# Adding expert rows by accumulating scatters instead of two result copies

**Profile.** How to read it: one execution, slowest core, us unless ns; L and a number is a source line. 1 busy time by engine, 2 the same in 40 slices (tenths; PEclk the granted TensorE clock), 3 DMA queues, 4 the chain that set the end, 5 groups by cost and what they waited for, 6 DMA issues and landing times.

```text
span 515.8 us, 14884 instructions
## 1 busy us (share of the span) xinstructions
PE 418.1 (81%) x6165; PEld 332.8 (65%) x6177; DVE 326.5 (63%) x1040; ACT 206.6 (40%) x491; POOL 126.0 (24%) x145
## 2 busy tenths in 40 slices
PE   4988998979969886799999999984955999978200
PEld 1766876868758575477777777753623999968200
DVE  5655755756767665567898989887895234223144
ACT  3854644545433424255665665522110242422001
POOL 2091000000030000000000000133037777777741
PEclk9989999999998998899999999998567899998755
DMA  6680000000000000000000000001101253431152
GB/s 183 190 247 4 3 4 4 4 4 4 4 3 4 4 4 2 1 1 1 2 1 2 0 0 0 0 1 42 41 1 46 51 133 93 135 95 52 51 163 82
DMA packets 27273, 21.42 MB, mean 42 GB/s; under 512 B 3014, under 2 KB 23628, under 8 KB 27212
## 3 DMA queue, kind: packets, MB, share of 16 engines
q1 hardware_dynamic: 24076, 15.29, 10.4%
q0 software_dynamic: 2560, 5.25, 3.8%
q10 hardware_dynamic: 576, 0.00, 0.1%
HBM read 13.71 MB, written 6.82 MB: 40 GB/s over the span
## 4 chain that ended last, share of the span: by engine, by line
PE 54%; POOL 16%; DVE 13%; issue 10%; ACT 3%; DMA 2%; SPq 1%; ACTq 0%; DVEq 0%; POOLq 0%
POOL pool_x L438 8%; POOL results L449 7%; PE ps L569 6%; PE ps L726 5%; PE ps L499 5%; PE ps L727 5%; PE ps L557 5%; PE ps L542 4%; PE ps L500 4%; PE ps L501 4%; PE ps L697 4%; PE ps L708 3%; PE ps L764 1%; DVE hot_lo L1251 1%; PE ps L725 1%
## 5 line engine op out<-in xcount | busy, mean ns | idle before, releaser
L1550 ACT ACTIVATE hT<-ps 128x640 f32<-128x640 f32 x32 | 22.6, 705 | 76.4 <-PE ps L501 76.1
L438 POOL DMA_INDIRECT pool_x<-x_rows,t_src x40 | 40.3, 1008 | 17.8 <-issue 11.9
L449 POOL DMA_INDIRECT results<-pool_a,t_dst x40 | 39.0, 976 | 12.2 <-issue 12.2
L726 PE MATMUL ps<-w_ih,pool_k 128*128 128x384 f32 x96 | 38.8, 486 | 1.3 <-ACT pool_k L1491 0.7
L836 PE MATMUL ps<-cpr,hT 128*128 128x128 f32 x280 | 34.3, 284 | 5.6 <-DVE pool_a L1299 5.6
L727 PE MATMUL ps<-w_hh,pool_a 128*128 128x384 f32 x96 | 38.8, 486 | 0.0
L417 POOL TENSOR_TENSOR wqkv<-wqkv,pool_x 128x256 f32<-128x256 f32 x7 | 5.0, 726 | 132.6 <-DVE wqkv L1111 132.6
L836 PEld LDWEIGHTS ps<-cpr,hT 128*128 128x128 f32 x280 | 33.4, 200 | 6.2 <-DVE pool_a L1299 6.1
L569 PE MATMUL ps<-wo,ctxT 128*128 128x128 f32 x256 | 34.2, 288 | 2.2 <-issue 2.2
L569 PEld LDWEIGHTS ps<-wo,ctxT 128*128 128x128 f32 x256 | 31.5, 200 | 3.5 <-issue 2.8
L1379 ACT ACTIVATE pc<-sc 128x512 f32<-128x512 f32 x16 | 10.1, 631 | 53.0 <-DVE sc L930 52.8
(11 more groups left out here) (244 smaller groups left out, 1034.9 us busy)
## 6 DMA issues: line engine op xcount, KB each, us to landing
results<-zeros SPq DMA_DIRECT2D x4, 512.0 KB, 5.9
cfc<-in_L_ffn_c_fc SPq DMA_DIRECT2D x8, 256.0 KB, 2.9
cpr<-in_L_ffn_c_proj SPq DMA_DIRECT2D x8, 256.0 KB, 3.4
wqkv<-in_L_attn_qkv_kernel SPq DMA_DIRECT2D x6, 256.0 KB, 4.4
xg<-in_x SPq DMA_DIRECT2D x16, 64.0 KB, 2.8
x_rows<-pool_v SPq DMA_DIRECT2D x2, 512.0 KB, 3.2
xg<-results SPq DMA_DIRECT2D x4, 256.0 KB, 4.5
ctx_t<-results SPq DMA_DIRECT2D x4, 256.0 KB, 4.9
```

The lines of the kernel that those rows point to most:

```text
L438: pool.indirect_dma_start(xe[:, c, :], None, x2_rows[:, :], bass.IndirectOffsetOnAxis(t_src[:, c:c + 1], 0)).then_inc(ld_xe[e], 16)
L449: pool.indirect_dma_start(results[:, :], bass.IndirectOffsetOnAxis(t_dst[:, c:c + 1], 0), eo[:, r, j, :], None).then_inc(returned[r], 16)
L726: pe.matmul(bank[:, 0:3 * D], updT[:, b % 2, t * P:(t + 1) * P], w_ih[:, :], start=False, stop=False)
L1550: act.activation(hT[:, r, f, :].rearrange("p (b n) -> p b n", b=2), ps[:, b0:b0 + 2, 0:CAP // 2], ACT.Gelu).then_inc(gelu_done, 1)
```

**Old kernel.**

| | before |
|---|---|
| median of 3 runs | 522.1 us (518.17 to 523.78) |
| profiled execution, its own time | 517.57 us |
| its span in the profile | 515.8 us |
| PE busy | 418.1 us (81%) |
| DVE busy | 326.5 us (63%) |
| ACT busy | 206.6 us (40%) |
| POOL busy | 126.0 us (24%) |

**Reference program.**

```python
topv, topi = jax.lax.top_k(xf @ w_g, 2)
...
h = gelu(jnp.einsum('ecd,edh->ech', exp_batches, c_fc), approximate=False)
exp_out = jnp.einsum('ech,ehd->ecd', h, c_proj)
out = jnp.einsum('nec,ecd->nd', cb, exp_out)
...
x = _layernorm(x + out)
```

**Patch.**

`results` now has one row for each token, which is first filled with x2, and the scatters add into it. An expert's scatters wait for those of the expert before, since a token's two rows come from two experts. The tail loads this one array, two quarters on SyncE's queue and two on ScalarE's, and both additions in the tail are gone. The zeroing of `results` and its source tile are gone, too.

```diff
-        results = nc.dram_tensor("results", [TOPK * N + E * CAP, D], F32, kind="Internal").ap()
+        results = nc.dram_tensor("results", [N + E * CAP, D], F32, kind="Internal").ap()
...
-            sp.wait_ge(zeroed, 1)
-            for a in range(TOPK * N // (P * 8)):
-                sp.dma_start(results[a * P * 8:(a + 1) * P * 8, :].rearrange("(p j) c -> p j c", j=8),
-                             zeros[:, :].unsqueeze(1).to_broadcast([P, 8, D])).then_inc(r_zeroed, 16)
...
+            for half in range(2):
+                sp.dma_start(results[half * N // 2:(half + 1) * N // 2, :].rearrange("(t p) c -> p t c", p=P),
+                             x2[:, half * T // 2:(half + 1) * T // 2, :]).then_inc(r_begun, 16)
...
             for r in range(2):
                 sp.wait_ge(returned[r], 16 * NT // 2)
-            for q in range(4):
-                for k in range(TOPK):
-                    sp.dma_start(part[k][:, 4 * q:4 * q + 4, :],
-                                 results[k * N + q * 512:k * N + (q + 1) * 512, :].rearrange("(t p) c -> p t c", p=P)
-                                 ).then_inc(ld_part[q], 16)
+            for q in (0, 2):
+                sp.dma_start(xg[:, 4 * q:4 * q + 4, :], results[q * 512:(q + 1) * 512, :].rearrange("(t p) c -> p t c", p=P)
+                             ).then_inc(ld_part[q], 16)
...
             def send_back(e, r):
+                if e > 0:
+
+                    pool.wait_ge(returned[1 - r], 16 * CT * ((e + 1) // 2))
                 if e < E - 1:
                     pool.wait_ge(eo_ready, e + 1)
...
                     pool.indirect_dma_start(results[:, :], bass.IndirectOffsetOnAxis(t_dst[:, c:c + 1], 0),
-                                            eo[:, r, j, :], None).then_inc(returned[r], 16)
+                                            eo[:, r, j, :], None, compute_op=ALU.add).then_inc(returned[r], 16)
...
-            pool.wait_ge(r_zeroed, 16 * TOPK * N // (P * 8))
+            pool.wait_ge(r_begun, 32)
...
-            for q in range(4):
-                pool.wait_ge(ld_part[q], 32)
-                pool.tensor_tensor(xg[:, 4 * q:4 * q + 4, :], xg[:, 4 * q:4 * q + 4, :], ctx_t[:, 4 * q:4 * q + 4, :], ALU.add
-                                   ).then_inc(halves_added, 1)
...
             for q in range(4):
-                g0, g1 = 4 * q, 4 * q + 4
-                dve.wait_ge(halves_added, q + 1)
-                link(dve.tensor_tensor(h[:, g0:g1, :], xg[:, g0:g1, :], x2[:, g0:g1, :], ALU.add))
-                for t in range(g0, g1):
-                    last = dve.bn_stats(st[:, t, :], h[:, t, :])
+                dve.wait_ge(ld_part[q], 16)
+                for t in range(4 * q, 4 * q + 4):
+                    last = dve.bn_stats(st[:, t, :], xg[:, t, :])
...
+            for r in range(2):
+                act.wait_ge(returned[r], 16 * NT // 2)
+            for q in (1, 3):
+                act.dma_start(xg[:, 4 * q:4 * q + 4, :], results[q * 512:(q + 1) * 512, :].rearrange("(t p) c -> p t c", p=P)
+                              ).then_inc(ld_part[q], 16)
```

More of the change, by code:

```diff
@@ L67, in build @@
         not_before = sb("not_before", [P, P], BF16)
-        zeros = sb("zeros", [P, D])
         lnv = sb("lnv", [P, 8])
@@ L126, in build @@
         tile_hot = pool_v[:, T * D:T * D + QN * NT // 2].bitcast(BF16).rearrange("p (q l) -> p q l", l=NT)
-        part = [xg, ctx_t]
         row_i = sb("row_i", [P, TOPK * T + 1], I32)
@@ L213, in build @@
         consts = sem("consts")
-        zeroed = sem("zeroed")
         dve_link = sem("dve_link")
@@ L235, in build @@
              "t3_full", "updT_ready", "g_full", "sq_ready", "rz_ready", "npre_ready", "new_ready", "h_ready"))
-        r_zeroed, x2_stored, rows_a, rows_b, wts_ready, rows_full, wts_full, wts_kept, dst_ready, src_ready = (sem(n) for n in (
-            "r_zeroed", "x2_stored", "rows_a", "rows_b", "wts_ready", "rows_full", "wts_full", "wts_kept", "dst_ready", "src_ready"))
+        r_begun, x2_stored, rows_a, rows_b, wts_ready, rows_full, wts_full, wts_kept, dst_ready, src_ready = (sem(n) for n in (
+            "r_begun", "x2_stored", "rows_a", "rows_b", "wts_ready", "rows_full", "wts_full", "wts_kept", "dst_ready", "src_ready"))
         sum_ready, x2_scale, x2_low, x2_high = (sem(n) for n in ("sum_ready", "x2_scale", "x2_low", "x2_high"))
-        halves_added, y_sums = sem("halves_added"), sem("y_sums")
+        y_sums = sem("y_sums")
         lo_ready, hi_ready = sem("lo_ready"), sem("hi_ready")
@@ L368, in _ @@
                                base=S - 1, pattern=[[S, P // S], [0, S]], channel_multiplier=-1).then_inc(consts, 1)
-            pool.memset(zeros[:, :], 0.0).then_inc(zeroed, 1)
             pool.memset(not_before[:, :], 0.0).then_inc(consts, 1)
@@ L380, in _ @@
             pool.iota(iota_pi[:, :], pattern=[[1, P]], base=0, channel_multiplier=0).then_inc(consts, 1)
-            pool.iota(t_dst[:, :], pattern=[[P, NT]], base=TOPK * N + 1, channel_multiplier=1).then_inc(consts, 1)
+            pool.iota(t_dst[:, :], pattern=[[P, NT]], base=N + 1, channel_multiplier=1).then_inc(consts, 1)
             def link(count, ins):
@@ L463, in _ @@
                     fetch(e + AHEAD)
-            for q in range(4):
-                pool.wait_ge(ld_part[q], 32)
-                pool.tensor_tensor(xg[:, 4 * q:4 * q + 4, :], xg[:, 4 * q:4 * q + 4, :], ctx_t[:, 4 * q:4 * q + 4, :], ALU.add
-                                   ).then_inc(halves_added, 1)
             pool.wait_ge(y_sums, 1)
             for t in (6, 7):
-                last = pool.tensor_scalar(h[:, t, :], h[:, t, :], mv[:, t, 0:1], rs[:, t:t + 1], ALU.subtract, ALU.mult)
+                last = pool.tensor_scalar(h[:, t, :], xg[:, t, :], mv[:, t, 0:1], rs[:, t:t + 1], ALU.subtract, ALU.mult)
             last.then_inc(y_pool, 1)
@@ L1259, in _ @@
             dve.wait_ge(src_ready, 1)
-            link(dve.scalar_tensor_tensor(t_tmp[:, :], t_row[:, :], 0.5, spare_row[:, :], ALU.is_lt, ALU.mult))
-            dve.scalar_tensor_tensor(t_dst[:, :], t_row[:, :], -1.0, t_tmp[:, :], ALU.add, ALU.add).then_inc(dst_ready, 1)
+            link(dve.scalar_tensor_tensor(t_wt[:, :], t_row[:, :], 0.5, spare_row[:, :], ALU.is_lt, ALU.mult))
+            dve.tensor_tensor(t_dst[:, :], t_tmp[:, :], t_wt[:, :], ALU.add).then_inc(dst_ready, 1)
             split_weights(0, 0, 0)
@@ L1337, in _ @@
             for t in range(8, T):
-                last = dve.tensor_scalar(h[:, t, :], h[:, t, :], mv[:, t, 0:1], rs[:, t:t + 1], ALU.subtract, ALU.mult)
+                last = dve.tensor_scalar(h[:, t, :], xg[:, t, :], mv[:, t, 0:1], rs[:, t:t + 1], ALU.subtract, ALU.mult)
                 if t % 4 == 3:
@@ L1559, in _ @@
                 experts(pair)
+            for r in range(2):
[3 more added lines that the diff above has]
+                              ).then_inc(ld_part[q], 16)
             act.wait_ge(y_sums, 1)
             for t in range(6):
-                last = act.activation(h[:, t, :], h[:, t, :], ACT.Identity, bias=rt[:, t:t + 1], scale=rs[:, t:t + 1])
+                last = act.activation(h[:, t, :], xg[:, t, :], ACT.Identity, bias=rt[:, t:t + 1], scale=rs[:, t:t + 1])
                 if t in (3, 5):
```

**Effect.** The kernel now needs 4.5% more time.

The changed kernel takes 544.25 us in the median (541.85 to 547.43, 4 runs), against 520.67 us of the kernel before in the same session. The ratio is 1.0447, with a 95% interval of 1.0397 to 1.0497: 4.5% slower. The profiled execution has a span of 540.0 us, 24.2 us more than the 515.8 us of before. A ratio with an interval compares executions alone in which the core was not in its slower state, so it can differ a little from the quotient of two medians.

What follows compares the result with a forecast made beforehand. GpSimd's row of 80 indirect transfer issues from 385 us was taken as the bound. Waits and last landing +8.8 us, tail -5.9 us and zeroing nothing gave about +3 us: 525 us, range 517 to 536.

Steps and rivals of the forecast that it cites:

- the price of issuing: GpSimd's 80 indirect transfers from 385 us: 1.28 us from start to start, 0.97 us busy and 0.31 us issue.
- the time to land: Scatters into HBM: an adding one lands 3.2 us after its start, a plain one 2.25 us; last landing +0.95 us.
- a side remark: Upward case at GpSimd's scatters: issues 0.3 us longer for the adding form would cost 40 x 0.3 = 12 us.
- The waits for order: Before the first scatter of experts 4 to 7: four waits of 1.95 us, 7.8 us; 1.0 us each if adding is free.
- The tail: After the last landing: four loads over two queues and no additions take about 7 us instead of 12.9 us, -5.9 us.
- the zeroing at the start: At the kernel's start, where PE waits for other loads: removing the zeroing changes nothing.
- The strongest way to the other side: Scatters and tail: adding lands in 2.25 us, waits cost 4 us against 6 us saved, kernel about 518 us.

Runs made afterwards that it cites:

- the mix of forms: The kernel before with each expert's five scatters in different forms (plain or adding; 128, 64 or 32 rows, or half-length rows), some rows missing: 536.57 us, one execution.

**Why the prediction was wrong.**

The prediction said about 525 us (517 to 536), with 0.40 for slower by over 1%. The kernel took 544.25 us, beyond the range.

**The step that failed was the price of issuing.** The prediction saw that the chain from 385 us on is GpSimd issuing 80 indirect transfers back to back, and then put the old 1.28 us from start to start on the adding scatters too. It counted the adding only in the time to land. But GpSimd is busy 1.57 us with the issue of an adding scatter of 128 rows and 0.97 us with a plain one. That is the main cause of the slowdown: 40 x 0.59 = 23.6 us, on a path on which no longer issue is hidden: the scatters never waited for their rows. With the adding alone put into the kernel before, the kernel took 543.63 us against 521.49 us, and with all of the change but the adding it took 518.12 us. The prediction had longer issues as a side remark, at 0.3 us and 12 us in all, half of what was there, and left them out of the sum.

**The time to land was nearly right as a number, by luck.** The estimate was 3.2 us from the start of the issue, and the last scatter took 3.34 us, where a plain one took 2.25 us. The prediction put the increase down to reading the row in HBM and writing it back. But 0.6 of the 1.1 us more is GpSimd's own longer issue, since the time runs from its start. The other 0.5 us is in the DMA engines: they work 0.86 us on the 144 packets of the last adding scatter (from 519.7 to 520.6 us) and 0.36 us on the 32 packets of the last plain one (from 489.5 to 489.9 us). How much of that is the reading and how much the number of packets, no run separates. Had the estimate been taken apart in this way, it would have raised the question of what the issue costs.

**The waits for order** were forecast at four, where no fetches stand between two experts, and there are four. They were to cost 7.8 us and cost 6.3 us, 1.58 us each. Two errors work against each other here. The longer issue itself covers 0.59 us of each landing, and the prediction left out 0.27 us from a landing to the start of the next issue: 3.17 + 0.27 - 1.86 = 1.58 us. The second error alone shows with plain scatters. With the waits alone put into the kernel before, the kernel took 525.92 us against 521.49 us, and its trace has 2.24 + 0.27 - 1.28 = 1.23 us for each wait, 4.9 us in all, where the prediction had 1.0 us for each.

The Trainium skill, page "DMA: Bandwidth & Descriptors", section "Rules for kernel authors", says that an accumulating DMA reads its destination and writes it later, that another write between the two is lost, and that one has to wait for the earlier DMA's semaphore. So these waits belong to the price of adding into shared rows; no run here left them out of a kernel with shared rows.

**The tail**, from the last landing to the end, was to save 5.9 us by four loads over two queues in place of eight over one, and by the two additions that go. It saved 6.5 us, 19.1 us against 25.6 us. That the zeroing at the start is worth nothing was right as well: the first scatter starts at 418.9 and 419.1 us.

**The strongest way to the other side**, adding that lands as fast as plain writing, with 518 us, is close to the time of the changed kernel with plain scatters in place of adding ones, 518.12 us. It needs both the issues and the landing of plain scatters, and the adding form has neither (1.57 against 0.97 us, 3.34 against 2.25 us). Even that kernel is not clearly faster than the kernel before, by a ratio of 0.9964 (0.9927 to 1.0001).

With the measured terms the sum of the prediction would have been +23.0 for the issues ahead of the last, +6.3 for the waits, +1.1 for the last landing and -6.5 for the tail, +23.9 us against 24.2 us in the spans.

**What to carry to other kernels.**

When a transfer's form changes, here from writing to adding, ask first what the engine that issues it pays, above all where its issues stand back to back in the chain of waits. A latency from issue to landing holds the issue in it, so subtract that before putting it down to memory. Here an array less to zero, load and add saved 6.5 us in the tail, once; adding cost 0.59 us in each of 40 issues and 6.3 us for their order.

**What the runs showed of the hardware.**

- An adding indirect scatter of 128 rows of 512 B keeps GpSimd busy for 1.57 us against 0.97 us for a plain one. It takes 1.44 us for 64 rows and 1.34 us for 32, and 1.57 us for 128 rows of 256 B: rows count, bytes hardly. The 0.30 us between two issues is the same for both forms.
- In the packets of GpSimd's queue an adding scatter shows one for each row and 16 more (144 for 128 rows), and a plain one 32. This was seen for single scatters of 128, 64 and 32 rows (144, 80 and 48) and of 128 half rows (144), and it fits the totals: 7040 with 40 adding scatters of 128 rows, 4416 with the mix of forms, 2560 with plain ones alone. The packets of the last scatter begin 0.6 us after the end of its issue in both forms. That the issue is longer because GpSimd prepares these packets one by one is argued, not shown: it fits the growth with rows of 2 to 3 ns, but a larger part, 0.39 us against a plain scatter of 64 rows, is there with 32 rows already, and no run took that part apart.
- The Trainium skill, page "DMA: Bandwidth & Descriptors", section "SWDGE vs HWDGE vs iDMA", says that a GpSimd core computes the descriptors of such a transfer in software before the engines move anything, and that accumulating is open to this path alone. The traces agree as far as they go: no packet of the last scatter moves until its issue is over, the larger part of the cost sits in GpSimd's busy time, 1.57 against 0.97 us, and the queue takes 26.5% of the engines' time from 385 us on, far from full. That no other engine could issue the adding scatters, no run here shows.
- The slower scatters also hold up the experts: in the changed kernel VectorE idles 45.3 us ahead of its first use of a buffer whose scatters have not landed (19.1 us before), and TensorE in turn 14.1 us for VectorE (5.6 us before). It costs nothing here, as GpSimd had rows to scatter whenever it came to them: its idle time before the scatters is 11.0 us of issue and the 7.6 us of the four waits for order.
